# Two-layer graph network on one core: in the sum stage three one-hot tiles by one VectorE comparison, and block numbers loaded six at a time

### What does this kernel compute?

```python
def _L1_gnn_ref(x, edge_index, edge_attr, edge_t, Wm, bm, Wr, br):
    row, col = (edge_index[0], edge_index[1])
    msg = jnp.concatenate([x[col], edge_attr, edge_t], axis=1)
    agg = jax.ops.segment_sum(msg, row, num_segments=x.shape[0])
    out = agg @ Wm + bm
    out = 0.5 * out + (x @ Wr + br)
    return out
edge_index = jnp.stack([src, dst])
x = _layernorm(x + _L0_gnn_ref(x, src, dst, L0_gnn_W, L0_gnn_a_left, L0_gnn_a_right), axis=-1)
x = _layernorm(x + _L1_gnn_ref(x, edge_index, edge_attr_32, edge_attr_32_n2, L1_gnn_Wm, L1_gnn_bm, L1_gnn_Wr, L1_gnn_br), axis=-1)
```

### Which lines change?

ScalarE makes one of the four one-hot tiles instead of two (EARLY = 1). VectorE makes the other three by one `tensor_tensor` comparison of 128x384 with broadcast operands instead of one `tensor_scalar` of 128x128 for each tile. The block numbers are no longer read one for each item: at every sixth item (`c % SLOTS == DEPTH`) six are read one behind the other into six registers, in the same place, between `rel` and the comparison.

```diff
-EARLY = 2
+EARLY = 1
...
         @block.vector
         def _(dve):
+            named = {}
+
             def step(i, c):
                 k = i * SLOTS + c
                 u, v, s = c % DEPTH, (c - 2) % DEPTH, c % SLOTS
...
                     nc.vector.tensor_scalar(rel[:, u, :], rec[:, s, :, RW - 1], g.b128[:, SRC, bass.ds(k, 1)], None, ALU.subtract).then_inc(s_rel, 1)
-                b = bass.ds(dve.value_load(g.bt[0:1, SRC, bass.ds(k - 2, 1)], min_val=0, max_val=NB), 1) if item(i, c - 2) else None
+                if isinstance(k, int) and k == 2 or c >= DEPTH and c % SLOTS == DEPTH:
+                    for ahead_by in range(1 if c < DEPTH else SLOTS):
+                        if item(i, c + ahead_by - 2):
+                            named[id(i), c + ahead_by] = dve.value_load(g.bt[0:1, SRC, bass.ds(k + ahead_by - 2, 1)], min_val=0, max_val=NB)
+                b = bass.ds(named.pop((id(i), c)), 1) if item(i, c - 2) else None
                 if item(i, c):
                     dve.wait_ge(s_rel, k + 1)
-                    for j in range(EARLY, CH):
-                        hot_j = nc.vector.tensor_scalar(hot[:, u, j, :], g.iota[:, 0:P], rel[:, u, j:j + 1], None, ALU.is_equal)
-                    hot_j.then_inc(s_hot_b, 1)
+                    nc.vector.tensor_tensor(hot[:, u, EARLY:CH, :], g.iota[:, 0:P].unsqueeze(1).to_broadcast([P, CH - EARLY, P]),
+                                            rel[:, u, EARLY:CH].unsqueeze(2).to_broadcast([P, CH - EARLY, P]), ALU.is_equal).then_inc(s_hot_b, 1)
                 if b is not None:
                     dve.wait_ge(s_sum, k - 1)
                     at_least(dve, s_acc, k - 2)
```

### What did one profiled run look like?

How to read it: one execution, slowest core, us unless ns; L and a number is a source line. 1 busy time by engine, 2 the same in 40 slices (tenths; PEclk the granted TensorE clock), 3 DMA queues, 4 the chain that set the end, 5 groups by cost and what they waited for, 6 DMA issues and landing times. The chain is left out here.

```text
span 5111.0 us, 148573 instructions
## 1 busy us (share of the span) xinstructions
PE 3485.2 (68%) x31371; PEld 3080.3 (60%) x31372; DVE 2837.5 (56%) x14426; ACT 2670.0 (52%) x6600; POOL 3186.5 (62%) x3306
## 2 busy tenths in 40 slices
PE   5667666676667667766666666666666666688886
PEld 4556656665656656655555555656566666576675
DVE  6666666666666666673444444444444444455556
ACT  3556555655555565653333333333333333487787
POOL 3777777777777777517777777777777777300000
PEclk7776667667676776776888787777777777799998
DMA  4222222222222222205555555655556565477675
GB/s 117 55 55 55 55 55 55 55 55 55 55 55 55 55 55 55 40 22 131 133 134 134 135 134 133 134 132 134 133 133 135 132 134 135 127 192 190 191 191 160
DMA packets 766500, 535.58 MB, mean 105 GB/s; under 512 B 553853, under 2 KB 567108, under 8 KB 766144
## 3 DMA queue, kind: packets, MB, share of 16 engines
q1 hardware_dynamic: 661376, 316.99, 30.8%
q0 software_dynamic: 104896, 216.58, 14.9%
HBM read 419.96 MB, written 115.07 MB: 105 GB/s over the span
## 5 line engine op out<-in xcount | busy, mean ns | idle before, releaser
L829 POOL DMA_INDIRECT records<-rec,to x1639 | 1605.8, 980 | 522.7 <-issue 442.6
L447 POOL DMA_INDIRECT rows<-node_table,meta x1639 | 1560.1, 952 | 501.0 <-issue 473.6
L883 PE MATMUL ps_g<-wm,feat 128*128 128x128 f32 x3624 | 1054.5, 383 | 0.0
L844 ACT ACTIVATE apart<-dsts,nid 128x512 bf16<-128x512 int32 x453 | 326.9, 722 | 1255.3 <-DMA feat<-feat_h 1255.2
L530 PE MATMUL ps_o<-rows,wgt 128*128 128x130 f32 x3624 | 779.8, 381 | 75.0 <-DVE wgt L621 70.6
L899 DVE TENSOR_SCALAR rel<-meta,b 128x4 f32<-128x4 int32 x453 | 121.5, 268 | 1231.7 <-DMA feat<-feat_h 1231.6
L882 PE MATMUL ps_g<-first,hot_t 128*128 x5436 | 771.7, 263 | 0.0
L883 PEld LDWEIGHTS ps_g<-wm,feat 128*128 128x128 f32 x3624 | 762.2, 260 | 0.0
L512 PE MATMUL ps_x<-identb,rows 128*128 128x128 bf16 x3624 | 390.9, 273 | 536.8 <-DMA rows<-node_table,meta 515.6
L530 PEld LDWEIGHTS ps_o<-rows,wgt 128*128 128x128 f32 x3624 | 668.6, 275 | 91.2 <-DVE wgt L621 87.2
L512 PEld LDWEIGHTS ps_x<-identb,rows 128*128 128x128 bf16 x3624 | 295.2, 124 | 622.5 <-DMA rows<-node_table,meta 596.8
(11 more groups left out here) (186 smaller groups left out, 5756.8 us busy)
## 6 DMA issues: line engine op xcount, KB each, us to landing
rec<-records SPq DMA_DIRECT2D x453, 258.0 KB, 2.9
dsts<-dst_h SPq DMA_DIRECT2D x453, 256.0 KB
feat<-feat_h SPq DMA_DIRECT2D x453, 128.0 KB
rows<-node_table,meta POOLq DMA_INDIRECT x1639
records<-rec,to POOLq DMA_INDIRECT x1639
meta<-meta_h SPq DMA_DIRECT2D x907, 4.0 KB
node_table<-second SPq DMA_DIRECT2D x1, 3275.0 KB, 20.3
xt_sb<-xt SPq DMA_DIRECT2D x1, 3200.0 KB, 12.7
```

Of the source, the lines that this page charges most:

```text
L447: pool.indirect_dma_start(out=rows[:, s, j, :], out_offset=None, in_=g.table_d, in_offset=bass.IndirectOffsetOnAxis(ap=meta[:, s, j, 0:1], ...
L829: pool.indirect_dma_start(out=g.rec_d, out_offset=bass.IndirectOffsetOnAxis(ap=to[:, s, j:j + 1], axis=0), in_=rec[:, s, j, :], in_offset= ...
L844: nc.scalar.activation(apart[:, :], dsts[:, c % SLOTS, :], ACT.Abs, bias=g.nid[:, bass.ds(k, 1)], scale=-1.0).then_inc(s_apart, 1)
L883: mm = nc.tensor.matmul(to_j, feat[:, s, j * P:(j + 1) * P], g.wm2[:, :], start=False, stop=True)
```

### How long did it take before?

| | |
|---|---|
| time, median of 3 (lowest, highest) | 5117.33 us (5114.18, 5117.67) |
| the profiled execution: time, span | 5113.0 us, 5111.0 us |
| busy in the span: PE, DVE, ACT, POOL | 68%, 56%, 52%, 62% |
| sum stage | about 4450 to 5077 us of the span, 453 items |
| `rel` in the sum stage, 4500 to 4900 us | 288 in 400 us |
| 4600 to 4800 us: busy PE, DVE, ACT, POOL | 166.95, 119.41, 160.15, 0.00 us |
| 4600 to 4800 us: granted clock, DMA share | 1.00, 0.70 |

### What was predicted before the run?

VectorE's own stream was taken to bound the sum stage: six items at 6 x 1.0 + 3.4 + 0.2 = 9.6 us against 8.3, 1.3 more, 75 times, +98 us, giving 5215 us, range 5165 to 5290.

### Did it help?

Run time went up by 4.8%.

The changed kernel takes 5358.78 us (median of 4 runs, 5354.87 to 5363.7) beside 5115.76 us before: ratio 1.0477, 95% interval 1.0459 to 1.0495, so 243 us slower. It was forecast slower, at 5215 us with 5290 as the upper end; the time lies beyond that.

What follows compares the result with a forecast made beforehand.

Steps and rivals of the forecast that it cites:

- VectorE's stream limits the stage, and TensorE waits for it: Sum stage: VectorE waits only for its own `rel` and sequencer, TensorE waits for `hot`; 1.3 us an item before the change.
- 9.6 us for six items: Sum stage after the change: 6 x 1.0 + 3.4 + 0.2 us for the jump, against 8.3 before.
- the fall of the clock: TensorE idling some 3 us at each batch could lower its granted clock from 1.00; held by the range's upper end.
- the whole forecast of 98: Sum stage: 1.3 us more for every six items, 75 times, adding 98 us to the kernel.
- an item without a load: Sum stage on VectorE: 0.33 us `rel` to comparison, 0.47 to the add, 0.20 to the next `rel`, 1.0 us in all.
- consecutive loads don't overlap: VectorE's six loads start 0.56 to 0.65 us apart; `rel` to comparison grows to 3.7 us at every sixth item.
- the wide comparison would bring the add 0.08 us later: Sum stage on VectorE: comparing 384 elements takes 0.55 us, so the add follows after about 0.47 us instead of 0.39.

### Why the kernel became slower, and why the prediction fell short

The main cause is the batch of six register loads, in two parts. With single loads and everything else of the change kept, the kernel took 5094.79 us; with the batch 5358.78 us, 264 more. The parts, from runs:

| | us |
|---|---|
| before | 5116 |
| wide comparison and one ScalarE tile, single loads | 5095 (-21) |
| and the loads in batches of six, TensorE kept at work in the gap | 5223 (+129) |
| and TensorE left idle in the gap | 5359 (+135) |

**That VectorE's stream limits the stage, and TensorE waits for it: right for the kernel before, not for the changed one.** The prediction took TensorE to be off the path and priced only VectorE's stream, at 9.6 us for six items. After each batch TensorE had done nothing for 3.5 to 4.2 us; the matmuls behind it then ran at a granted clock of 0.50, an item took 1.7 us, and VectorE waited for TensorE's result in the adds. Six items took 400/207 x 6 = 11.6 us. This is the step that failed: the fall of the clock was named as a risk and left to the upper end of the range, 75 us above the forecast, though it cost 135 us, more than the whole forecast of 98. Rows of before pointed at it: at full clock TensorE was busy 167 of 200 us, 1.16 us of each item's 1.39, which is already above the 1.0 us that was forecast for an item without a load, so at half the clock it had to become the slowest engine for a few items. Measured, an item's 8 matmuls take 5.74/6 = 0.96 us one behind the other at full clock, just about VectorE's 0.93, and 1.7 us at half.

The Trainium skill, "TensorE: Matmul & The Clock Gate", section "Why this matters for your kernels", warns of idle gaps between bursts of matmuls, behind which the array runs at half rate. The traces agree: 0.50 behind the gaps of the changed kernel, 1.00 where other matmuls filled them.

**That consecutive loads don't overlap: right, but each was sized too small.** From SyncE's six loads, 0.56 us apart, the prediction took 0.6 for VectorE. They started 0.70 us apart, and `rel` to comparison took 4.34 us, not 3.7. The load instruction is 0.30 us on both kernels; the arithmetic on the address and on the value makes the rest.

**Why batching loses even at full clock.** A single load is worked off in part while `rel` runs and its semaphore comes back. With single loads `rel` to comparison took 0.64 us on average, without a load 0.26, so a load showed with 0.38 us (0.32 in the shortest items). In a batch each further load shows with its full 0.70. With six at once and the gaps filled, `rel` to comparison took 4.21 us on average (3.98 of wait behind 0.22 of `rel`), which is (4.21 - 0.26)/6 = 0.66 us an item, 0.28 more than for single loads: 453 x 0.28 = 127 us by this estimate, and 129 were measured. With three at once it took 2.06 us (157.5/86 of wait behind 0.22), so 0.60 an item, 0.22 more or 100 us, and 102 were measured. The number of loads was the same in all of them.

**That the wide comparison would bring the add 0.08 us later and so lengthen each item: wrong, with ScalarE's smaller part it gained 21 us.** The instruction was sized rightly (forecast 0.55, measured 0.558 us). But the item's length was set by VectorE's sequencer, not by the engine behind it: with single loads the next load started ahead of `rel` on the engine, and the 0.08 us more of the comparison vanished there. An item took 400/299 = 1.34 us instead of 1.39. One comparison instead of two leaves the sequencer one instruction less to issue; that this is the source of the gain is argued, since no run split it from ScalarE's smaller part. What speaks for it is that VectorE never waits for ScalarE in this stage, neither in the kernel before nor with the wide comparison and single loads.

The Trainium skill, "VectorE: DVE Perf Modes", section "The TRN2 errata — SBUF-src ops pay a fixed extra latency per instruction", gives (N + 151)/0.96 ns for a float32 `tensor_tensor` add of N elements. Worked out from it, the comparison of 384 elements would take 557 ns, an estimate. The trace agrees, with 558.

**That an item without a load takes 1.0 us: nearly right, 0.93 measured**, of which `rel` to comparison was 0.26 and not 0.33. This and the undersized loads cancelled by luck: with the clock kept up six items took 400/249 x 6 = 9.6 us, the forecast's sum, and the kernel 5223 us beside a forecast of 5215. What the forecast lacked was the clock.

### What carries over to other kernels?

A register load on an engine's sequencer is cheapest where the sequencer would wait anyway, so one for each step behind an instruction that has to finish first is better than several at once: here 0.38 us on average against 0.70. Batching work saves nothing if it keeps its cost and loses its cover. And a stall is priced on every engine that it starves: ask how long TensorE will be idle, what clock it has behind that, and whether it is still faster than the rest at half the clock.

### What did the runs show of the hardware?

Adding 14 matmuls of 128x512 bf16 in each gap, over 3 us of work that nobody reads, made the kernel 135 us faster, since the clock stayed at 1.00. With gaps of 1.4 to 2.1 us, in the run with three loads at once, the clock averaged 0.94 from 4600 to 4800 us, and most gaps left it at 1.00; with gaps of 3.5 to 4.2 us it averaged 0.80, and the matmuls behind the gaps ran at 0.50. And VectorE's sequencer ran ahead of its engine by an instruction or two, so that an instruction 0.08 us longer on the engine cost nothing.
